# The projection's bias: a product on TensorE, or an addition on GpSimd to the residual rows

## What was changed

The bias is loaded into all 128 partitions and multiplied by tanh(g) once. In each batch GpSimd adds it to the residual rows at slot 25, behind `sel` and ahead of the second weight split of the same slot; VectorE's residual step waits for that addition in place of the load. The two products with `bp` (one for each half of proj), the tile and its preparation go.

```diff
-        bp = sb("bp", [128, 256], F16)
+        bias = sb("bias", [128, 256])
...
+            def add_bias(b):
+                pool.wait_ge(s_xr[b.par], 16 * (b.half + 1))
+                if isinstance(b.n, int) and b.n == 0:
+                    pool.wait_ge(s_made, 2)
+                settle(pool, pool_waits_over)
+                pool.tensor_tensor(xr[:, b.par], xr[:, b.par], bias[:].unsqueeze(1).to_broadcast([128, 2, 256]), ALU.add).then_inc(bias_added, 1)
...
                     if n := due(b, h, USES["o"] + 1):
                         split_o(n)
+                    if n := due(b, h, 25):
+                        add_bias(n)
                     for k in range(3):
                         if n := due(b, h, W_SPLIT[k]):
                             split_weights(n, k)
...
                             for c in (0, 1):
-                                mm(dst, l[:, c, t * 128:t * 128 + 128], wp[:, s, c, :], n == 0 and c == 0, False)
-                        last = mm(dst, ones16[:], bp[:], False, True)
+                                last = mm(dst, l[:, c, t * 128:t * 128 + 128], wp[:, s, c, :], n == 0 and c == 0, n == 2 and c == 1)
...
-                for r in (0, 32):
-                    link(dve.tensor_copy(bp[r:r + 1], braw[r:r + 1]))
-                dve.tensor_tensor(bp[32:33], braw[32:33], bp[32:33], ALU.subtract).then_inc(s_made, 1)
+                dve.wait_ge(s_tanh, 1)
+                dve.tensor_scalar(bias[:], bias[:], tgx[:, 0:1], None, ALU.mult).then_inc(s_made, 1)
...
                     dve.wait_ge(filled, use(n, "proj") + 1)
-                    dve.wait_ge(s_xr[n.par], 16 * (n.half + 1))
+                    dve.wait_ge(bias_added, n.n + 1)
                     xrow = xr[:, n.par].rearrange("p t c -> p (t c)")
                     dve.scalar_tensor_tensor(xrow, misc[:], tgx[:, 0:1], xrow, ALU.mult, ALU.add).then_inc(emptied, 1)
```

More of the change, by code:

```diff
@@ L241, in flamingo_block @@
         praw = sb("praw", [128, 2, 256])
-        braw = sb("braw", [33, 256])
+        bias = sb("bias", [128, 256])
         rout = sb("rout", [128, 2, 8])
@@ L378, in flamingo_block @@
         s_const = sem("const_loaded")
+        bias_added = sem("bias_added")
         s_made = sem("const_made")
@@ L576, in _ @@
                     sp.dma_start(praw[r:r + 32, a // 2], wprojT[c * 128 + a * 32:c * 128 + a * 32 + 32]).then_inc(s_const, 16)
-            for r in (0, 32):
-                sp.dma_start(braw[r:r + 1], b_proj.rearrange("(a n) -> a n", a=1)).then_inc(s_const, 16)
+            sp.dma_start(bias[:], b_proj.rearrange("(a n) -> a n", a=1).to_broadcast([128, 256])).then_inc(s_const, 16)
             sp.dma_start(rout[:], router_w.rearrange("(k p) n -> p k n", p=128)).then_inc(s_const, 16)
@@ L690, in _ @@
             chain(pool.memset(seen[:], 0.0))
-            chain(pool.memset(bp[:], 0.0))
             chain(pool.memset(ks[:], 0.0))
@@ L818, in _ @@
         def _(act):
-            act.wait_ge(s_const, 224)
+            act.wait_ge(s_const, 208)
             act.activation(tgx[:], tgx[:], ACT.Tanh).then_inc(s_tanh, 1)
@@ L1192, in first_constants @@
             def first_constants():
-                dve.wait_ge(s_const, 224)
+                dve.wait_ge(s_const, 208)
                 link(dve.tensor_scalar(wraw[:, :, 0:256], wraw[:, :, 0:256], D ** -0.5, None, ALU.mult))
```

## What the kernel has to compute

```python
x = x + tanh(g_xattn[0]) * attention(layernorm(x), ctx)     # ends in: out @ w_proj.T + b_proj
x = x + tanh(g_ffn[0]) * moe(layernorm(x))                  # 8 experts, top 2, capacity 2560
```

## Where the time went without the edit

| | before |
|---|---|
| time, median of 3 runs | 2063.0 us (2060.28 to 2063.53) |
| the profiled execution: time, span | 2059.11 us, 2057.2 us |
| busy over the span: PE, DVE, ACT, POOL | 94%, 68%, 50%, 41% |
| busy from 60 to 860 us (attention): PE, DVE, ACT, POOL | 765.8, 666.8, 599.0, 575.1 us of 800 |
| granted TensorE clock from 60 to 860 us | 0.99 |

### Its profile

How to read it: one execution, slowest core, us unless ns; L and a number is a source line. 1 busy time by engine, 2 the same in 40 slices (tenths; PEclk the granted TensorE clock), 3 DMA queues, 4 the chain that set the end, 5 groups by cost and what they waited for, 6 DMA issues and landing times.

```text
span 2057.2 us, 57101 instructions
## 1 busy us (share of the span) xinstructions
PE 1943.0 (94%) x19223; PEld 1472.1 (72%) x19223; DVE 1406.2 (68%) x4535; ACT 1035.6 (50%) x2759; POOL 835.2 (41%) x989
## 2 busy tenths in 40 slices
PE   3999999999999999849999999999999999999998
PEld 1455555555555555427789989998998998899897
DVE  6688888888888888547975555555555555555554
ACT  1677777777777777613333333333333333333332
POOL 4567777777777777430023211112211121212122
PEclk8899999999999999859999999999999999999999
DMA  3556666656656665432226444352251252252251
GB/s 111 154 185 189 195 188 192 190 190 190 190 190 190 190 190 185 165 105 77 76 67 198 100 131 117 99 152 37 35 157 28 40 155 35 35 155 32 37 156 26
DMA packets 218339, 264.15 MB, mean 128 GB/s; under 512 B 58930, under 2 KB 198964, under 8 KB 218164
## 3 DMA queue, kind: packets, MB, share of 16 engines
q1 hardware_dynamic: 192580, 227.07, 34.2%
q0 software_dynamic: 25584, 34.75, 9.5%
HBM read 334.46 MB, written 100.31 MB: 211 GB/s over the span
## 4 chain that ended last, share of the span: by engine, by line
PE 81%; DVE 5%; issue 5%; ACT 5%; DMA 1%; SPq 1%; POOL 1%; ACTq 0%; DVEq 0%; POOLq 0%
PE pair L919 40%; PE o_ps L919 17%; PE ctx_ps L919 9%; PE misc L919 7%; PE self_ps L919 3%; PE misc L932 3%; ACT p L835 1%; DVE negall L1265 1%; PE ctx_ps L982 1%; DVE xr L1349 1%; ACT p L840 1%; ACT oT L825 1%; PE pair L947 1%; DVE gall L1317 1%; ACT xT L825 1%
## 5 line engine op out<-in xcount | busy, mean ns | idle before, releaser
L919 PE MATMUL pair<-eTh,wb 128*128 128x256 f16 (+1 forms) x4800 | 661.5, 262 | 1.5 <-DVE eTl L1503 1.5
L906 ACT ACTIVATE sg<-pair 128x256 f32<-128x256 f32 x540 | 206.9, 383 | 675.7 <-PE pair L919 675.7
L1592 DVE TENSOR_TENSOR h<-sg,pair 128x256 f32<-128x256 f32 x540 | 227.2, 421 | 429.8 <-ACT sg L906 428.6
L805 POOL DMA_INDIRECT out<-held,toki x122 | 190.3, 1560 | 755.5 <-DVE held L1514 638.4
L919 PEld LDWEIGHTS pair<-eTh,wb 128*128 128x128 f16 x4800 | 442.8, 99 | 45.7 <-DVE eTl L1503 1.9
L1265 DVE TENSOR_REDUCE negall<-pair 128x2 f32<-128x666 f32 x512 | 425.5, 833 | 69.3 <-PE pair L919 60.6
L919 PE MATMUL pair<-eTl,wb 128*128 128x256 f16 (+1 forms) x2400 | 433.6, 262 | 0.0
L835 ACT ACTIVATE p<-self_ps 128x512 f32<-128x512 f32 x512 | 305.1, 596 | 214.0 <-PE self_ps L919 205.8
L919 PE MATMUL pair<-kst,qst 48*128 48x333 f16 x1024 | 235.4, 312 | 6.2 <-DMA kst<-k_turn 4.6
L919 PEld LDWEIGHTS pair<-eTl,wb 128*128 128x128 f16 x2400 | 225.1, 98 | 22.2
L1508 DVE TENSOR_TENSOR hl<-h,hh 128x256 f16<-128x256 f32 x540 | 225.2, 417 | 0.0
(11 more groups left out here) (269 smaller groups left out, 2962.8 us busy)
## 6 DMA issues: line engine op xcount, KB each, us to landing
wb<-wsplit SPq DMA_DIRECT2D x76, 3072.0 KB, 12.9
wsplit<-wout SPq DMA_DIRECT2D x32, 768.0 KB, 3.3
kst<-k_turn SPq DMA_DIRECT2D x128, 126.0 KB, 2.5
xe<-slots SPq DMA_DIRECT2D x60, 260.0 KB, 2.9
qst<-q_turn SPq DMA_DIRECT2D x128, 96.0 KB, 2.2
k_turn<-ks SPq DMA_DIRECT2D x32, 336.0 KB, 2.9
xb<-x SPq DMA_DIRECT2D x32, 256.0 KB
q_turn<-qs SPq DMA_DIRECT2D x32, 256.0 KB, 2.1
```

What stands on the lines that cost most here:

```text
L805: pool.indirect_dma_start(out=out[:], out_offset=bass.IndirectOffsetOnAxis(ap=toki[:, t.k, s:s + 1], axis=0), in_=held[:, t.k, s], in_offs ...
L906: act.activation(sg[:, c % 2], bank[c % 4 // 2][:, c % 2, 0:TS], ACT.Silu, scale=1.0 / WS).then_inc(silu_done, 1)
L919: return pe.matmul(out_, l, r, start=start, stop=stop, **kw)
L1592: dve.tensor_tensor(h32[:, c % 2], sg[:, c % 2], bank[c % 4 // 2][:, c % 2, TS:2 * TS], ALU.mult).then_inc(mult_done, 1)
```

## Forecast, written ahead of the run

TensorE was taken to set the pace in the attention stage, with v delayed by the residual's wait for GpSimd: 29 x 0.7 = 20 us, and 2063 + 20 gives 2083 us. It predicted 2082 us, between 2064 and 2093.

## On the chip

New time over old: 1.0099, so slower.

| | before | after |
|---|---|---|
| time, median of 3 runs | 2063.0 us (2060.28 to 2063.53) | 2082.02 us (2081.11 to 2084.28) |
| ratio, 95% interval | | 1.0099 (1.0083 to 1.0115): slower, by 1.0% |
| the profiled execution: time, span | 2059.11, 2057.2 us | 2081.11, 2079.2 us |
| last residual operation of the attention stage starts at | 897.87 us | 918.83 us |
| one batch in the middle of that stage | 25.65 us | 26.56 us |

One batch is the distance between the starts of two residual operations, a mean over two batches (457.47 to 508.76 us before, 468.46 to 521.59 us after). The last residual operation comes 21.0 us later and the span is 22.0 us longer, so nearly all of the loss lies in the attention stage.

What follows compares the result with a forecast made beforehand.

Steps and rivals of the forecast that it cites:

- The 7 us that TensorE saves: Attention stage, TensorE: 64 bias products of 0.11 us go, 7 us in all, swallowed in the wait before v.
- GpSimd starts the addition where the weight split stood: GpSimd's backlog, begun with qs: the addition comes just behind sel, where wout started, at 508.16 us, with no idle time before.
- The addition takes 1.15 us: GpSimd's new addition over 128x512 fp32: 1.15 us, estimated from the ks subtraction of that size.
- starts 0.7 us later in 29 batches, 20 us in all: TensorE's v after the projection: start moves from 509.55 to about 510.25 us, 0.7 us later, 20 us over 29 batches.
- The last batches gain a few tenths: End of the attention stage: the last batches, with no splits in front, gain a few tenths.
- The other side: Addition much cheaper, or GpSimd there before 507.5: residual keeps its place, saved products tighten the path, about 2056 us; faster 0.10.

## Review

### Why the prediction was right in its time, and where its steps missed

The main cause: the residual operation on VectorE, which frees the bank for TensorE's next product, now waits for GpSimd's addition. GpSimd reaches that addition only at the end of its backlog, and the wait holds up TensorE once a batch. Shown by taking away the wait: with the same addition at the same place, but on a tile that nobody reads or waits for, the kernel took 2056.89 us, against 2082.02 us for the change. The kernel before took 2060.59 us beside that run and 2063.0 us beside the change. Moving the addition nine slots earlier, to slot 16, ahead of the backlog, gave 2048.59 us.

- *The 7 us that TensorE saves on the two bias products of each batch are swallowed by its wait for the residual.* Right. With neither products nor addition the kernel took 2059.07 us, 0.9994 (0.9985 to 1.0004) of the kernel before; the change with two products of zeros put back took 2082.41 us, as the change itself. The second half's product shows up in that wait (31.6 against 34.3 us); where the first half's goes was not followed.
- *GpSimd starts the addition where the weight split stood, some 10 us after the split of q that begins its run (qs).* Right to the hundredth in the batch shown: 9.96 us in both traces, with no idle time before it.
- *The addition takes 1.15 us, like GpSimd's subtraction of that size.* Too short: 1.26 us. Both of its inputs are fp32, where the subtraction has one in fp16; whether that is the reason was not tried. The Trainium skill's "GPSIMD Engine Reference", section "Elementwise — side-by-side cycle accounting", gives 4497 ns for an fp32 `tensor_tensor` add of 2048 elements, which scaled to 512 is an estimate of 1.12 us; this trace says 1.26 us.
- *v, the product on TensorE that waits for the residual, starts 0.7 us later in 29 batches, 20 us in all.* The mis-sized term. The residual waited for GpSimd in 26 batches, not 29, and a batch grew by 0.91 us (25.65 to 26.56): 0.79 us between qs and v (0.11 of it the longer addition), the rest behind v. There TensorE's scores wait 24 times for VectorE's row maxima (negall), 4.1 us in all, where the kernel before had 3 such waits in its whole trace. VectorE's list is late there. Its operation xn and GpSimd's third weight subtraction, in the kernel before and in the changed one:

```profile
510.64 1.16 POOL L717 TENSOR_TENSOR wout<-wst,wout 128x512 f16<-128x512 f32 x1
511.34 0.62 DVE L1341 TENSOR_SCALAR xn<-xb,mv,rs 128x256 f32<-128x256 f32 x1
...
523.90 1.16 POOL L715 TENSOR_TENSOR wout<-wst,wout 128x512 f16<-128x512 f32 x1
524.19 1.03 DVE L1347 TENSOR_SCALAR xn<-xb,mv,rs 128x256 f32<-128x256 f32 x1
```

In both xn ends 0.16 us after the subtraction, but it starts 0.29 us behind the subtraction's start where it started 0.70 us behind it, and so takes 0.41 us longer. That this brings on the 24 waits is read from the order in the trace and was not tried. 26 x 0.91 is 23.7 us.
- *The last batches gain a few tenths.* Not settled. The last three distances between residual operations sum to 79.7 us in the changed kernel against 82.0 us before, but to 82.5 us in the change with the products put back, so a gain of 2.3 us is this trace's and not shown to be the change's. 23.7 - 2.3 - 0.3 at the start is 21.1 us, beside the 21.0 us that the trace shows and the 19.0 us of the medians. The loss in the batches was taken 3.7 us too small, and what made up for it was not foreseen; that the time met the predicted 2082 us so closely is in part luck.
- *The other side: GpSimd reaches the addition early enough, the residual keeps its place, and the saved products bring 2056 us.* The step that failed. A residual that merely keeps its place gains nothing: with neither products nor addition a batch took 25.64 us, as before. With the addition at slot 16 the residual came earlier, a batch took 25.31 us and the kernel 2048.59 us, more than the products' 7 us. In the kernel before, a small VectorE addition ahead of the residual (`gall`, 0.16 us at its shortest) takes 1.07 us in a typical batch, ending with GpSimd's subtraction of ks (at 508.07 and 508.04 us). At slot 16 the addition, 1.27 us, takes up the 0.7 us of idle time that GpSimd had before qs and moves the rest of its list back by about 0.6 us against VectorE's. `gall` then falls beside the shorter cast and takes 0.44 us, and the residual follows the projection. Only there did the products count: put back in that kernel, they lengthen its undisturbed batches by 0.10 to 0.16 us. That kernel as a whole took 2063.69 us, with eight batches 1.3 to 2.9 us longer, in which TensorE waits for VectorE and in five of which the granted clock is 0.94; what sets these off was not tried.

### What to carry to other kernels

GpSimd was busy for only 41% of the run, and that did not tell what work moved to it would cost; where in its in-order list the work landed did. The same 1.26 us addition cost 0.91 us a batch at the end of a backlog, and nothing nine slots earlier, where the batch even got 0.34 us shorter. Before counting a saved product as time, look at what the next operation on that engine waits for; here it was VectorE, which itself was held by GpSimd, so 7 us of removed products were worth nothing measurable. To tell whether a new operation costs by its work or by being waited for, run it once on a tile that nobody reads.

### What the runs showed of the hardware

- VectorE's small additions were held until a GpSimd operation that ran beside them ended: 16 elements took 1.05 us beside a 1.15 us subtraction and 0.44 us beside a 0.62 us cast, each ending within 0.04 us of it; the shortest took 0.16 us. The Trainium skill's page "SBUF — State Buffer", section "Who interferes with whom", states that a VectorE instruction with two SBUF inputs contends with a GpSimd instruction that reads SBUF, and that issue order decides which of the two blocks; the trace agrees, as GpSimd's operation had started first in both. The residual operation, whose one input lies in PSUM, took 0.73 us beside the idle addition and 0.73 us in the kernel before.
- A start 0.08 us earlier decided a case of this: VectorE's xn took 0.41 us where it began 0.08 us ahead of a GpSimd subtraction, which then took 1.33 us, and 1.31 us where both began together and the subtraction took 1.16 us.
- In the attention stage of the kernel with the addition at slot 16 and the products put back, the granted clock fell to 0.76 from 477 to 484 us, part of it at the lower of its two levels (four products of q took 1.04 us there, 0.61 us in the slot before). Ahead of it TensorE had been at work 4.81 of 5 us and then 4.29 of 5 us, at a granted clock of 1.00. The kernel with the addition at slot 16 but without the products shows no batch above 25.31 us in the middle of the stage.
